# A chunked state-space scan: the recurrence over chunks placed ahead of the causal masks, the states' products copied by ScalarE, and TensorE's long products placed in another order

**Profile.** The page is one execution under the profiler, slowest core; times in us unless marked ns, Lnnn a source line. Parts: engine busy times, 40 slices in busy tenths (PEclk is TensorE's granted clock), DMA queues, the critical chain, the costliest instruction groups (busy, mean ns, idle before and its releaser), DMA issues. The chain is left out here.

```text
span 2516.8 us, 78402 instructions
## 1 busy us (share of the span) xinstructions
PE 2091.9 (83%) x31266; PEld 1101.6 (44%) x31266; DVE 2073.7 (82%) x5467; ACT 1055.9 (42%) x1572; POOL 83.5 (3%) x28
## 2 busy tenths in 40 slices
PE   6784498988998998889888988998999899538886
PEld 2332144444444444444444444444444444327775
DVE  6885789988898898889888988898898886567775
ACT  4654244433443444344434444343444433204444
POOL 0000000000000000000000000000000000043310
PEclk9897799999998999999989999999998999668997
DMA  3565555444454454545444554555454334163300
GB/s 129 199 204 167 135 121 118 121 115 112 115 133 111 105 115 116 116 110 129 122 119 108 124 116 103 116 143 115 102 119 114 96 90 106 38 250 136 134 25 26
DMA packets 224669, 300.31 MB, mean 119 GB/s; under 512 B 96784, under 2 KB 114192, under 8 KB 218128
## 3 DMA queue, kind: packets, MB, share of 16 engines
q1 hardware_dynamic: 174416, 212.11, 33.2%
q10 hardware_dynamic: 48704, 78.68, 11.5%
q0 software_dynamic: 1152, 4.19, 0.5%
HBM read 240.85 MB, written 50.86 MB: 116 GB/s over the span
## 5 line engine op out<-in xcount | busy, mean ns | idle before, releaser
L668 PE MATMUL m_ps_a<-m_valT,m_w_bc 128*128 128x512 f32 x2048 | 1015.5, 642 | 61.1 <-DMA m_valT<-scratch_valT 33.4
L668 PEld LDWEIGHTS m_ps_a<-m_valT,m_w_bc 128*128 128x128 f32 x2048 | 397.5, 205 | 607.6 <-issue 602.7
L804 ACT ACTIVATE m_sq<-m_ps_a 128x512 f32<-128x512 f32 x256 | 152.9, 597 | 862.1 <-PE m_ps_a L668 817.5
L926 DVE TENSOR_TENSOR m_prod<-m_psi,m_shear 128x128 f32<-128x128 f32 x960 | 367.9, 383 | 1.1 <-ACT m_shear L794 1.0
L930 DVE TENSOR_TENSOR m_psi<-m_psi,m_prod 128x128 f32<-128x128 f32 x960 | 367.6, 383 | 0.5 <-issue 0.5
L680 PE MATMUL m_ps_s<-m_sq,m_head_sum 128*32 128x512 f32 x512 | 267.9, 606 | 24.4 <-ACT m_sq L804 24.4
L1066 DVE TENSOR_TENSOR m_g<-m_ps_g,m_causal 128x512 f32<-128x512 f32 x128 | 87.5, 687 | 170.3 <-PE m_ps_g L693 170.1
L693 PE MATMUL m_ps_g<-m_q,m_k 32*64 32x64 f32 x8192 | 129.3, 240 | 95.3 <-issue 94.7
L805 ACT ACTIVATE m_raw<-m_ps_a 128x512 f32<-128x512 f32 x256 | 151.6, 592 | 0.0
L693 PEld LDWEIGHTS m_ps_g<-m_q,m_k 32*64 32x64 f32 x8192 | 112.3, 140 | 89.2 <-issue 87.4
L221 PE MATMUL ps_w<-p_xnT,w_in 128*128 128x512 f32 x256 | 117.8, 613 | 17.4 <-ACT gate L284 17.2
(11 more groups left out here) (142 smaller groups left out, 3028.9 us busy)
## 6 DMA issues: line engine op xcount, KB each, us to landing
m_scale<-scratch_norm SPq DMA_DIRECT2D x256, 256.0 KB, 5.0
m_w_bc<-in_w_bcT ACTq DMA_DIRECT2D x252, 256.0 KB, 3.4
m_shear<-scratch_n_alpha SPq DMA_DIRECT2D x64, 256.0 KB, 5.1
m_shear<-scratch_beta SPq DMA_DIRECT2D x256, 64.0 KB, 3.8
m_det<-scratch_gd SPq DMA_DIRECT2D x256, 64.0 KB, 4.1
scratch_gateT<-gate SPq DMA_DIRECT2D x8, 1024.0 KB, 3.9
scratch_valT<-val SPq DMA_DIRECT2D x8, 1024.0 KB, 4.4
scratch_svgT<-svg SPq DMA_DIRECT2D x8, 1024.0 KB, 6.1
```

The source lines that it names most:

```text
L668: mm = pe.matmul(ps_a[j % 2].ap(), w_bc[:, j, kt, :], valT[:, kt, :], start=(kt == 0), stop=(kt == KI - 1))
L804: act.activation(sq[:, j % 2, :], ps_a[j % 2].ap(), ACT.Square).then_inc(sq_ready.sem, sq_ready.step)
L926: dve.tensor_tensor(prod.ap(), psi_t[half][:, :, :, :, t], shear_t[half][:, :, :, t].unsqueeze(1).to_broadcast([P, 2, 2, HALF * NC]), ALU. ...
```

**Timings so far.**

| | before |
|---|---|
| median of 3 runs | 2529.51 us (2527.91 to 2533.37) |
| the profiled execution's own time | 2518.47 us |
| its span in the profile | 2516.8 us |
| TensorE (PE) busy | 2091.9 us, 83% |
| VectorE (DVE) busy | 2073.7 us, 82% |
| ScalarE (ACT) busy | 1055.9 us, 42% |
| mean granted TensorE clock | 0.912 of full |

**Computes.**

```python
bc = jnp.einsum('bti,oi->bto', value, W_bc).reshape(Bsz, Tlen, H, 4, N)      # H = 32 heads, N = 32 states
bc = bc / (jnp.sqrt(jnp.sum(bc * bc, axis=-1, keepdims=True)) + EPS)
Bz, Bx, Cz, Cx = (bc[..., 0, :], bc[..., 1, :], bc[..., 2, :], bc[..., 3, :])
u = value.reshape(Bsz, Tlen, H, DH)                                          # DH = 16
def step(carry, inp):
    z, s = carry
    u_t, dt_t, k_t, Bz_t, Bx_t, Cz_t, Cx_t = inp
    dtE = dt_t[:, :, None, None]
    S = 1.0 / (1.0 + dt_t[..., None] * k_t[..., None] + (dt_t * dt_t)[..., None] * A)
    z = S[..., None] * (z - dtE * A[None, :, :, None] * s + dtE * (Bz_t[..., None] * u_t[:, :, None, :]))
    s = s + dtE * z + dtE * (Bx_t[..., None] * u_t[:, :, None, :])
    y = jnp.einsum('bhn,bhnd->bhd', Cz_t, z) + jnp.einsum('bhn,bhnd->bhd', Cx_t, s)
    return ((z, s), y)
```

**Change tried.** In `mix`: (1) ScalarE copies the states' products from PSUM to a new SBUF tile `dX` in two activations. VectorE's recurrence reads that copy, and stands ahead of the masks, no longer behind them. (2) TensorE waits for that copy before the scores. (3) TensorE's products change places: product 0 is split around the states' products, products 1 and 2 follow the scores at once, and product 3 stands ahead of the outputs. (4) ScalarE's order follows: products 1 and 2 are evacuated, and the determinant's exponential taken, at the end of its round. (5) Two `psi` steps on VectorE move to a later place in the same group.

```diff
+        dX = sb("dX", [P, NC - 1, 2, DH])
+        dX_ready = sig("dX_ready", HG)
...
-                def inner(b, group):
+                def inner(b, group, ahead):
                     s = group % 2
+                    if ahead:
+                        product(b, group + 2, 0, (0, 1, 2))
                     pe.wait_ge(kT_ready.sem, kT_ready.at(b, group * 2 + 1))
                     pe.wait_ge(u_in[s].sem, u_in[s].at(b, group // 2))
                     pe.sem_inc(passed, 1)
-                    chunk_states(s).then_inc(dX_made.sem, dX_made.step)
+                    for c in range(NC - 1):
+                        chunk_states(s, c)
+                    if ahead:
+                        product(b, group + 2, 0, (3,))
+                    pe.wait_ge(dX_ready.sem, dX_ready.at(b, group))
                     pe.wait_ge(q_ready.sem, q_ready.at(b, group))
-                    scores(s)
+                    for c in range(NC):
+                        scores(s, c)
+                    if ahead:
+                        product(b, group + 2, 1, range(KI))
+                        sum_squares(b, group + 2, 0)
+                        product(b, group + 2, 2, range(KI))
+                        sum_squares(b, group + 2, 1)
...
                 def outputs(b, group, more):
                     s = group % 2
+                    if more:
+                        product(b, group + 2, 3, range(KI))
+                        sum_squares(b, group + 2, 2)
                     pe.wait_ge(g_ready.sem, g_ready.at(b, group * 2 + 1))
...
                 def body(b, last):
                     for group in range(HG):
-                        if not (last and group >= LAST - 1):
-                            products(b, group + 2, range(1, NJ))
                         outputs(b, group, not (last and group >= LAST - 1))
                         if not (last and group == LAST):
                             transpose_k(b, group + 1)
-                            if not (last and group >= LAST - 2):
-                                products(b, group + 3, (0,))
-                            inner(b, group + 1)
+                            inner(b, group + 1, not (last and group >= LAST - 2))
...
+                def copy_dX(b, group):
+                    act.wait_ge(dX_made.sem, dX_made.at(b, group))
+                    act.wait_ge(X_ready.sem, X_ready.at(b, group * (NC - 1) - 1))
+                    for odd in range(2):
+                        count = NC // 2 - odd
+                        ins = act.activation(dX[:, odd:NC - 1:2].rearrange("p c r d -> p c (r d)"),
+                                             ps_g[:, 2 + odd, PAIRS * C:PAIRS * C + count * 2 * DH
+                                                  ].rearrange("p (c e) -> p c e", c=count), ACT.Copy)
+                    ins.then_inc(dX_ready.sem, dX_ready.step)
...
                         if more:
-                            evacuate(b, group + 2, 1, loads)
-                            evacuate(b, group + 2, 2, loads)
-                        if not last:
-                            scale_beta(b + 1, group)
-                        if here:
-                            det_inverse(b, unit)
-                        if more:
-                            evacuate(b, group + 2, 3, loads)
+                            evacuate(b, group + 2, 3, not (last and group == LAST - 2))
                             norms(b, group + 2)
                         if here:
                             copy_kT(b, unit)
                         store_y(b, group)
-                        if not (last and group >= LAST - 2):
+                        if here:
+                            copy_dX(b, unit)
+                        if ahead:
                             evacuate(b, group + 3, 0, not (last and group == LAST - 3))
                         if more:
                             det_log(b, group + 2)
+                        if not last and group == 0:
+                            scale_beta(b + 1, 0)
+                        if not last and group < LAST:
+                            scale_beta(b + 1, group + 1)
+                        if ahead:
+                            evacuate(b, group + 3, 1, not (last and group == LAST - 3))
+                            evacuate(b, group + 3, 2, not (last and group == LAST - 3))
+                        if more:
+                            det_inverse(b, group + 2)
...
-                        for two in range(2):
-                            heads = slice(two * 2, two * 2 + 2)
-                            dve.wait_ge(g_made.sem, g_made.at(b, group))
-                            dve.tensor_tensor(g[:, heads, :].rearrange("p h (c t) -> p h c t", c=PAIRS),
...
-                        dve.wait_ge(dX_made.sem, dX_made.at(b, group))
+                        dve.wait_ge(dX_ready.sem, dX_ready.at(b, group))
...
-                                dve.tensor_tensor(V.ap(), ps_dX(c), X[:, c - 1], ALU.add).then_inc(own.sem, own.one())
+                                dve.tensor_tensor(V.ap(), dX[:, c], X[:, c - 1], ALU.add).then_inc(own.sem, own.one())
...
+                        for two in range(2):
+                            heads = slice(two * 2, two * 2 + 2)
+                            dve.wait_ge(g_made.sem, g_made.at(b, group))
+                            dve.tensor_tensor(g[:, heads, :].rearrange("p h (c t) -> p h c t", c=PAIRS),
```

More of the change, by code:

```diff
@@ L658, in _, with product @@
                 pe.wait_ge(const_set, 5)
[L660 to L674, removed]
+                def product(b, group, j, parts):
+                    for kt in parts:
+                        if kt == 0:
+                            pe.wait_ge(w_in[j].sem, w_in[j].at(b, group))
+                            pe.wait_ge(raw_ready.sem, raw_ready.at(b, group * NJ + j - 2))
+                        if group % HG == 0 and j == 0:
+                            pe.wait_ge(val_in[kt].sem, val_in[kt].at(b, group // HG))
+                        mm = pe.matmul(ps_a[j % 2].ap(), w_bc[:, j, kt, :], valT[:, kt, :],
+                                       start=(kt == 0), stop=(kt == KI - 1), skip_group_check=True)
+                        if kt == KI - 1:
+                            mm.then_inc(a_made.sem, a_made.step)
+                        elif group % HG == LAST and j == NJ - 1:
+                            mm.then_inc(val_used[kt].sem, val_used[kt].step)
                 def sum_squares(b, group, j):
@@ L684, in rows_of @@
                     return slice(c % 2 * C, (c % 2 + 1) * C)
[L686 to L705, removed]
+                def scores(s, c):
+                    cols, into = slice(c * C, (c + 1) * C), slice(c // 2 * C, (c // 2 + 1) * C)
+                    for part in range(2):
+                        for h in range(HP):
+                            heads = slice(h * N, (h + 1) * N)
+                            mm = pe.matmul(ps_g[rows_of(c), h, into], k[s][heads, part, cols], q[s][heads, part, cols],
+                                           start=(part == 0), stop=(part == 1), skip_group_check=True)
+                    if c == NC - 1:
+                        mm.then_inc(g_made.sem, g_made.step)
@@ new lines, in chunk_states @@
+                def chunk_states(s, c):
+                    for part in range(2):
+                        for h in range(HP):
+                            heads = slice(c // 2 * P + h * N, c // 2 * P + (h + 1) * N)
+                            mm = pe.matmul(ps_dX(c)[h * N:(h + 1) * N, part, :], kT[rows_of(c), part, heads],
+                                           u[rows_of(c), s, c // 2, h * DH:(h + 1) * DH], start=True, stop=True,
+                                           skip_group_check=True)
+                    if c == NC - 2:
+                        mm.then_inc(dX_made.sem, dX_made.step)
@@ L735, in inner_outputs, with outer_outputs @@
                     return mm
+                def outer_outputs(s, c):
+                    cols = slice(c * C, (c + 1) * C)
+                    for part in range(2):
+                        for h in range(HP):
+                            heads = slice(h * N, (h + 1) * N)
+                            pe.matmul(ps_y[h * N:h * N + DH, cols], X[heads, c - 1, part, :],
+                                      q[s][heads, part, cols], start=False, stop=(part == 1),
+                                      skip_group_check=True)
                 def outputs(b, group, more):
                     s = group % 2
+                    if more:
+                        product(b, group + 2, 3, range(KI))
+                        sum_squares(b, group + 2, 2)
                     pe.wait_ge(g_ready.sem, g_ready.at(b, group * 2 + 1))
@@ L744, in outputs @@
                     if more:
-                        sum_squares(b, group + 2, NJ - 1)
+                        sum_squares(b, group + 2, 3)
                     pe.wait_ge(X_ready.sem, X_ready.at(b, (group + 1) * (NC - 1) - 1))
@@ L748, in outputs @@
```

(41 more changed lines are left out.)

**Predicted.** VectorE and TensorE were both nearly full; with the masks' wait gone, TensorE sets the period. Gains of 0.8 (k), 1.0 (gaps), 0.3 (clock) less 0.4 (copies) make 1.7 us a group, 109 us over 64: 2421 us, range 2365 to 2490.

**Outcome.** Run time went down by 6.6%.

| | before | after |
|---|---|---|
| median | 2528.71 us (2518.72 to 2533.37, 4 runs) | 2358.57 us (2356.95 to 2364.94, 4 runs) |
| ratio, with its 95% interval | 1 | 0.9337 (0.9304 to 0.9370) |
| span of the profiled execution | 2516.8 us | 2355.2 us |
| TensorE busy | 2091.9 us | 2026.4 us |
| VectorE busy | 2073.7 us | 2053.6 us |

The kernel is 170 us faster, 2.7 us for each of the 64 groups. That is 56% more than the 109 us of the forecast, and 6 us under the lower end of its range.

A forecast was written before the change was run, and what follows sets the result against it.

The forecast's parts named there:

- account of the masks and of k: VectorE's masks wait 2.4 us a group for the scores; with the recurrence put first, this wait should go.
- 0.8 us a group for k: TensorE's wait for k, 1.0 us a group, comes from VectorE being late and should mostly go, giving 0.8 us.
- The gaps: TensorE's 2.1 us a group idle before scores and products, no releaser shown, should halve: 1.0 us gained.
- The wait for the copies: New TensorE wait for ScalarE's copies of the states' products, estimated to cost 0.4 us a group.
- The clock: Fewer gaps on TensorE mean fewer slow product matmuls behind them (6.12 against 3.70 us for eight): 0.3 us a group gained.
- 190 us as the gain if both engines closed up to 26.2 us a group: Larger-gain case: VectorE and TensorE both close up to 26.2 us a group, gaining about 190 us.
- The way to be slower: New wait before the scores stops TensorE every group, clock falls, products slow: 2560 us; chance of slower 0.08.

**Why the prediction was right in direction and too small.**

**The main cause.** In the kernel before, VectorE's masks waited for the scores in nearly every group, so k for the next group came late and TensorE stood still for it (60.7 us):

```profile
DVE m_g L1066 <- PE m_ps_g L693: 170.1, 56, 6.8
```

With the recurrence ahead of the masks the wait is gone. With only the masks put back in front, the changed kernel went from 0.9337 to 0.9769 of the time before, 4.3 of its 6.6 points, and TensorE's wait for k rose from 9.5 to 96.6 us. Product 0, split around the states' products, is the smaller part: with it alone made whole again the ratio was 0.9528, 1.9 points. The prediction's account of the masks and of k was right, and its size too: 0.8 us a group for k, and the two traces give 51.2 us / 64 = 0.8 us.

**The gaps, 1.0 us a group forecast.** The prediction expected TensorE's idle time with no releaser, in front of scores and products, to halve. In those two places it fell from 122.3 to 53.8 us, 1.1 us a group; in front of the states' products and the outputs it grew, so that over the scan it fell by 49.7 us (132.3 to 82.6 us), 0.8 us a group. The size was about right, the reason half right. The product between states and scores keeps TensorE from standing still twice: with it whole ahead of the states, the idle time in front of and inside the scores was 93.4 us, with it split 45.0 us. But the prediction did not see that the change also moved the loop's end, which no longer falls right behind the scores. That, together with the earlier scaling of beta, gave 0.9926 of the time before with nothing else changed.

**The wait for the copies, 0.4 us a group forecast: mis-sized.** It took 7.7 us in all, 0.12 us a group, since the last quarter of product 0 fills that time. With the product whole it took 40.7 us, 0.64 us a group, and even then mostly took the place of a gap: a kernel with the copies, but with masks first, product 0 whole and the two `psi` steps in their old places, had 54.1 us of gaps and 41.2 us of wait in the scores, where the kernel before had 94.7 us of gaps.

**The clock, 0.3 us a group forecast: the step that failed.** The prediction said that fewer gaps would give back a few tenths of a microsecond a group in slow products. The products' busy time fell by 48.4 us (1015.5 to 967.1), 0.76 us a group, and TensorE's whole busy time by 65.5 us for the same 31266 matmuls, 61 us of it in `mix`, 0.95 us a group. The granted clock between 300 and 1900 us rose from 0.94 to 0.99. The timelines show where: before, 44 of 252 runs of eight product matmuls took over 10% more than 3.70 us, 72 us too much in sum; after, 5 of 252 (62 of them cut to six by the split), 8 us too much.

Most of these slow runs stood behind the very gaps that the prediction named. Put down to the longest stop just before each, 29 stood behind a gap in the scores (48 us too much), 6 behind the loop's end (13 us), and only 8 behind a wait for k (11 us). So the slow products behind gaps took 61 us, 0.95 us a group. The rows that the prediction was made from had this: 16 gaps in 600 us, with up to 2.4 us lost behind each, are up to 1.9 us a group, and half of that is 0.9, not 0.3. And the gaps need not vanish for it. In the scores there were still 42 of them (46 before), but none over 1.4 us (3.1 before), and no run behind a scores' gap alone was slow. One such place of the kernel before:

```profile
1129.36 0.62 PE L693 MATMUL m_ps_g<-m_q,m_k 32*64 32x64 f32 x23 [2.59 <-issue]
1129.91 5.21 PE L668 MATMUL m_ps_a<-m_valT,m_w_bc 128*128 128x512 f32 x8
```

The prediction also took the wait for k at its length alone and left out the slow matmuls that came after some of these waits. Of 36 such waits before, 8 had slow products behind them, all of 2.0 us or longer. In this one the transposes (mostly 1.09 us) were slow too:

```profile
1268.09 1.97 PE L714 MATMUL m_ps_g<-m_ident,m_k 128*128 128x128 f32 x8 [3.83 <-DVE m_k L1029]
1269.85 5.13 PE L668 MATMUL m_ps_a<-m_valT,m_w_bc 128*128 128x512 f32 x8
```

The masks' wait is not all of its 3.83 us: VectorE waited 3.57 us for the scores and then stood 2.26 us at the start of its next row, with no releaser shown. With only the masks put back into the changed kernel, 18 runs behind waits for k were slow, 26 us too much in sum.

**The sum.** By the two traces a group lost 0.8 us of waiting for k, 0.8 us of gaps and 0.95 us of busy time, and paid 0.1 us for the copies: 2.4 us, against 1.7 us forecast, where `mix` grew shorter by 159 us, 2.5 us a group. The true time lay 6 us under the range. The forecast named 190 us as the gain if both engines closed up to 26.2 us a group; the group came to 27.0 us, with TensorE and VectorE busy 1501 and 1522 us of 1600.

**The way to be slower.** The prediction's strongest way to be slower was that TensorE would stop for the copies in every group, its clock would fall, and the time would be 2560 us. The stop came in 16 of 64 groups, 0.2 to 0.6 us long but for one of 1.9 us in the last row, and no product run behind one was slow.

**What stays open.** A kernel with only the loop's end moved and beta scaled earlier took 0.9926 of the time before; the two were not run apart. Its trace shows 14 us less idle time in front of TensorE's products, while on VectorE 10 us less waiting for ScalarE stand against 10 us more idle time with no releaser. The effect of the copies on top of it was too small to tell from nothing.

**What to carry to other kernels.**

Where two engines are both about 90% full and hand work to one another in a ring, look for the one wait that occurs in every round and put independent work in front of it; here that one reordering gave between half (alone) and two thirds (on top of the rest) of 6.6%. A stop of TensorE costs its length and, where it is long, slow matmuls behind it, so count both, and count how many stops there are. Here the matmuls' busy time fell by 65 us, more than the wait for k (51 us) or the gaps (50 us), and most of the slow products had stood behind gaps of 1.6 to 5.1 us. Where TensorE must wait for a copy of its own short results, a long matmul can fill the time: it brought the wait from 40.7 to 7.7 us. Look also at where the loop's end falls.

**What the runs showed of the hardware.**

TensorE's gaps with no releaser are tied to places in its program. After the change they come back at the same matmul in nearly every row, 213 to 217 us apart: for instance 22 states' products before the end of their run at 1059.44 and 1276.24 us, and 24 scores before the end at 1063.56 and 1280.09 us. Between those two gaps lie 22 + 2 + 104 = 128 matmuls, each with its weight load, or 256 instructions. The larger of the two queues that carry instructions moved 4.15 MB in 253 pieces, 16.4 KB each; 253 times 256 is 64768, and TensorE's matmuls and weight loads are 62532. This fits instructions arriving in blocks of 256 that come too late when TensorE runs through short matmuls of 10 to 16 ns each (112 states' products in 1.13 us, 112 outputs in 1.75 us); that was worked out from counts, and no run changed the block. The Trainium skill ("Runtime: NRT & Kernel Launch", section "Instruction fetch mechanics") states that an engine's instruction memory is refilled in 16 KiB blocks of 256 instructions and that crossing a block is mostly hidden; the size agrees with the 16.4 KB and the spacing, and inside runs of long products no such gap shows, but in short ones a gap took 0.3 to 3.1 us here.

The end of the row loop cost 4.1 to 5.1 us a row where it followed 240 short matmuls, and the products behind it ran slowly (5.39 to 6.25 us for eight). With the loop's end behind long products instead, and nothing done to the copies or the orders, no gap showed there, and the one behind the scores was 1.5 to 2.2 us. In the changed kernel, with the loop's end at that same place, it took 1.2 to 3.6 us, and in three rows of six the products behind it took 5.2 to 5.4 us; with the copies but with masks first, product 0 whole and the two `psi` steps in their old places, it showed in three rows, 3.5 to 4.3 us long. The same section of the Trainium skill says that a taken branch to a place outside the instructions at hand breaks the sequential fetch and stalls the engine. A gap once a row agrees; what sets its length is open, as it differs between kernels in which the same long products stand ahead of it.

Moving two of VectorE's short steps of the kernel before to a later place, so that k came 0.30 us sooner after the step ahead of it, gained nothing (1.0030, 1.0000 to 1.0059): VectorE then waited longer for the scores, 192.3 us against 170.1 us.
